# Cross-attention and mixture-of-experts kernel: VectorE's opening order, and two first loads on ScalarE's queue

**Trace summary.** The page is one execution under the profiler, slowest core; times in us unless marked ns, Lnnn a source line. Parts: engine busy times, 40 slices in busy tenths (PEclk is TensorE's granted clock), DMA queues, the critical chain, the costliest instruction groups (busy, mean ns, idle before and its releaser), DMA issues.

```text
span 108.5 us, 1846 instructions
## 1 busy us (share of the span) xinstructions
PE 99.0 (91%) x498; PEld 78.5 (72%) x498; DVE 87.2 (80%) x256; ACT 67.0 (62%) x132; POOL 71.3 (66%) x80
## 2 busy tenths in 40 slices
PE   0498998989799999999999989999999999999990
PEld 0135898957588888888888769888886877888780
DVE  0899759799599999788999997999999628996521
ACT  4004996999929627993794669747822857844420
POOL 1369892549996995589399912967990855893600
PEclk9999999999999999999999999999999999999999
DMA  2899981000000000037661002768710046563002
GB/s 63 250 257 311 310 271 48 0 0 6 0 0 0 3 0 0 18 93 200 208 210 69 0 0 42 249 195 190 237 71 0 12 130 199 208 218 127 4 0 97
DMA packets 7307, 11.65 MB, mean 107 GB/s; under 512 B 1334, under 2 KB 2742, under 8 KB 7296
## 3 DMA queue, kind: packets, MB, share of 16 engines
q1 hardware_dynamic: 7296, 11.53, 35.0%
HBM read 10.38 MB, written 1.15 MB: 106 GB/s over the span
## 4 chain that ended last, share of the span: by engine, by line
PE 35%; DVE 23%; DMA 12%; POOL 8%; SPq 8%; issue 6%; ACT 5%; DVEq 0%; POOLq 0%
SPq L226 7%; DMA routes<-route_dram 7%; PE pU L1049 3%; DMA route_dram<-routeT 3%; DVE pR L789 3%; POOL wL L341 3%; DVE xn L667 3%; PE pU L1054 3%; PE pY L1126 3%; PE pU L1046 3%; PE pY L1120 3%; PE pY L1121 3%; PE pG L1054 3%; PE pG L1046 3%; PE pG L1049 3%
## 5 line engine op out<-in xcount | busy, mean ns | idle before, releaser
L354 POOL TENSOR_TENSOR actL<-act,actH 128x512 fp32r<-128x512 f32 x30 | 38.4, 1293 | 18.7 <-ACT actH L524 14.0
L506 ACT ACTIVATE silu_s<-pG 128x512 f32<-128x512 f32 x32 | 18.7, 597 | 17.7 <-PE pG L1054 17.7
L800 DVE TENSOR_TENSOR act<-pR,routes 128x512 f32<-128x512 f32 x32 | 21.6, 686 | 2.1 <-PE pR L1103 1.1
L789 DVE TENSOR_TENSOR pR<-pU,silu_s 128x512 f32<-128x512 f32 x24 | 16.4, 693 | 5.6 <-PE pU L1054 4.7
L524 ACT CAST actH<-act 128x512 fp32r<-128x512 f32 x30 | 18.0, 616 | 2.7 <-DVE act L800 2.6
L1046 PE MATMUL pU<-xH,wH 128*128 128x512 f32 x32 | 13.3, 415 | 0.4 <-DVE sh_act L779 0.4
L1049 PE MATMUL pU<-xH,wL 128*128 128x512 f32 x32 | 12.6, 395 | 0.6 <-POOL wL L341 0.6
L1049 PE MATMUL pG<-xH,wL 128*128 128x512 f32 x32 | 12.6, 393 | 0.2 <-POOL wL L341 0.2
L1046 PE MATMUL pG<-xH,wH 128*128 128x512 f32 x32 | 12.7, 398 | 0.0
L1054 PE MATMUL pU<-xL,wH 128*128 128x512 f32 x32 | 12.6, 392 | 0.0
L1054 PE MATMUL pG<-xL,wH 128*128 128x512 f32 x32 | 12.6, 392 | 0.0
(11 more groups left out here) (142 smaller groups left out, 200.5 us busy)
## 6 DMA issues: line engine op xcount, KB each, us to landing
routes<-route_dram SPq DMA_DIRECT2D x48, 128.0 KB, 3.0
xs<-in_x SPq DMA_DIRECT2D x3, 256.0 KB, 4.0
out_dram<-xs SPq DMA_DIRECT2D x3, 256.0 KB, 3.3
wraw<-in_w_down SPq DMA_DIRECT2D x1, 512.0 KB, 7.5
cs<-in_ctx_kv SPq DMA_DIRECT2D x1, 462.0 KB
wraw<-in_w_gate SPq DMA_DIRECT2D x1, 384.0 KB, 5.7
wraw<-in_w_up SPq DMA_DIRECT2D x1, 384.0 KB, 8.1
csT<-in_ctx_t SPq DMA_DIRECT2D x2, 154.0 KB, 3.8
```

What stands on the lines that cost most here:

```text
L354: pool.tensor_tensor(actL[:, n % ABUF], act[:, n % FBUF], actH[:, n % ABUF].bitcast(f32), ALU.subtract).then_inc(actL_ok, 1)
L506: a.activation(silu_s[:, n % 2], pG[n % 2][:, :], ACT.Silu).then_inc(silu_ok, 1)
L789: v.tensor_tensor(pR[n % 2][:, :], pU[n % 2][:, :], silu_s[:, n % 2], ALU.mult).then_inc(gated_ok, 1)
L800: v.tensor_tensor(act[:, n % FBUF], pR[n % 2][:, :], routes[:, n % SLOTS], ALU.mult).then_inc(act_ok, 1)
```

**Starting point.**

| what | value |
|---|---|
| time, median of 3 runs | 110.7 us (110.55 to 111.33) |
| the profiled execution: its time, its span | 110.31 us, 108.5 us |
| TensorE (PE) busy | 99.0 us, 91% |
| VectorE (DVE) busy | 87.2 us, 80% |
| GpSimd (POOL) busy | 71.3 us, 66% |
| ScalarE (ACT) busy | 67.0 us, 62% |

**Computes.**

```python
x = x + attn(layernorm(x), ctx, ctx)          # x: 16 x 128 x 128, ctx: 16 x 77 x 128
#   attn: h = einsum('eth,efh->etf', x, w1); a = gelu(h, tanh form); einsum('etf,efh->eth', a, w2)
x = x + moe(layernorm(x), ...)                # 16 experts, the top 2 of each token, width 64
#   shared = (silu(x @ ws_gate) * (x @ ws_up)) @ ws_down
#   scores = sigmoid(x @ gate_w.T); top 2, normalised, times 2.5 -> route
#   g, u   = einsum('th,ehm->etm', x, w_gate), einsum('th,ehm->etm', x, w_up)
#   routed = einsum('te,eth->th', route, einsum('etm,emh->eth', silu(g) * u, w_down))
#   layernorm: (x - mean) / sqrt(var + 1e-5) over the last axis, without weights
```

**Change tried.** The memset of the tile warm is taken out of constants() and becomes VectorE's first instruction; the other three memsets move from behind the first statistics to a place behind the aggregation of group 1. The normalisation of rows 2 and 3, which stood behind the statistics of rows 4 to 11, now stands between the statistics and the aggregation of rows 4 to 7. The loads of identf and of the first part of csT are issued by ScalarE, ahead of its table load, instead of SyncE. TensorE's opening run has 10 products instead of 12.

```diff
--- before.py
+++ after.py
@@ -232,10 +232,8 @@
 
             load_x(0, 2, ld_x[0])
             load_x(2, 4, ld_x[1])
-            sp.dma_start(csT[:, 0:GB, :], ctx_t[:, 0:GB, :]).then_inc(ld_ct0, 16)
             load_x(4, 8, ld_x[2])
             load_x(8, 12, ld_x[3])
-            sp.dma_start(identf[:, :], eye).then_inc(ld_eye, 16)
             sp.dma_start(csT[:, GB:2 * GB, :], ctx_t[:, GB:2 * GB, :]).then_inc(ld_ct[0], 16)
             load_x(12, 16, ld_x[4])
             sp.dma_start(shraw[:, :], ws_gu).then_inc(ld_sh, 16)
@@ -529,6 +527,8 @@
                     a.wait_ge(yt_ps, g)
                 a.copy(yT[:, :], pY[:, :]).then_inc(yT_ok, 1)
 
+            a.dma_start(identf[:, :], eye).then_inc(ld_eye, 16)
+            a.dma_start(csT[:, 0:GB, :], ctx_t[:, 0:GB, :]).then_inc(ld_ct0, 16)
             load_gelu()
             evac0(0)
             evac0(1)
@@ -657,8 +657,10 @@
                 ins.then_inc(dve_seq, 1)
                 v.wait_ge(dve_seq, seq[0])
 
+            def zeros():
+                v.memset(warm[:, :], 0.0).then_inc(warm_in, 1)
+
             def constants():
-                v.memset(warm[:, :], 0.0).then_inc(warm_in, 1)
                 v.memset(route[:, :, :], 0.0)
                 v.memset(score[:, :, E:SC], ABSENT)
                 v.memset(top2[:, :, TOP:MAX8], ABSENT).then_inc(score_pad, 1)
@@ -812,17 +814,18 @@
                 sl = xs[:, g * GB:(g + 1) * GB, :]
                 v.tensor_tensor(sl, pY[:, :].rearrange("s (b h) -> s b h", h=H), sl, ALU.add).then_inc(y_ok, 1)
 
+            zeros()
             ln1_stats(0, 2, 0)
             ln1_aggr(0, 2)
-            constants()
             ln1_stats(2, 4, 1)
             ln1_aggr(2, 4)
             ln1_apply0(0)
             ln1_stats(4, 8, 2)
+            ln1_apply0(1)
             ln1_aggr(4, 8)
+            constants()
             ln1_stats(8, 12, 3)
             ln1_aggr(8, 12)
-            ln1_apply0(1)
             ln1_apply(1)
             ln1_stats(12, 16, 4)
             ln1_aggr(12, 16)
@@ -1153,7 +1156,7 @@
                     pe.matmul(y_last[b][:, 0:H], yT[:, b * S:(b + 1) * S], identf[:, :], start=False,
                               stop=True).then_inc(yt_ps, 1)
 
-            keep_warm(12)
+            keep_warm(10)
             transposes0(0)
             transposes0(1)
             attend0(0)
```

**Forecast.** The opening was taken as bound by VectorE, then a chain of waits through GpSimd's scales, the second norm, ScalarE and the weights' low parts, not TensorE. -0.13 + 0.64 = +0.5 us on 110.7 gave 111.2 us, range 110.2 to 112.5 us.

**Effect.** The kernel now needs 1.0% more time.

The changed kernel takes 112.06 us (median of 4 runs, 111.51 to 112.42) against 110.62 us (the kernel before, now with a fourth run); the ratio is 1.0104, with a 95% interval of 1.0062 to 1.0146. It is slower by about 1%. The profiled execution took 111.99 us, with a span of 110.2 us.

The account below looks back on a forecast made before the run.

Parts of the forecast that it names:

- The memsets: On VectorE before the last first-norm aggregation: normalising starts 0.13 us sooner, 0.64 us of memsets enter the busy stretch, +0.5 us.
- The loads: In the opening: loads land before they are needed on either side, so no term in the sum.
- The early normalisation: Rows 2 and 3 on VectorE: helps the first attention finish sooner, but gives nothing to GpSimd's chain.
- VectorE would come to the first residual without a wait: VectorE waited 0.60 us for the first attention before the residual at 11.58 us; now arrives at about 11.5 us by itself.
- The clock: TensorE, idle for longer after its opening run, may lose its clock; its short products double, costing 1 to 2 us.
- the likeliest case: Whole kernel: 110.7 + 0.5 = 111.2 us, with the possible clock loss left outside the sum.
- The passing-on: TensorE works without a gap after its 28.66 us wait for the weights' low parts; the chain's shift reaches the end in full.

**Why the prediction was right in direction and too small in size.**

The forecast was 111.2 us, 0.5 us slower than before, in a range of 110.2 to 112.5 us, with 0.28 on slower by over 1%. Measured were 112.06 us, 1.44 us slower than before, and 1.04% by the ratio, whose interval (0.62 to 1.46%) reaches to both sides of 1%. The range held it, but the sum had one of four terms: it found a third of the loss, and the rest came from steps that it had put at nothing or left as a risk.

**The main cause.** The opening of this kernel is a chain through VectorE's statistics and GpSimd's scales, and the change makes this chain about 0.9 us longer (first landing of x to the first normalisation of the second norm: 11.15 us before, 12.09 us after). With TensorE kept busy, so that the clock did not fall, but with all else of the change in place, the kernel was still 0.66% slower than before (0.35 to 0.96%), with 12.12 us on that chain. The clock of TensorE is the second cause: about 0.5 us in the traces. In the time it is about 0.4%, which the intervals do not resolve.

**The memsets: right, mechanism and size.** The step was that 0.64 us of memsets leave a place where VectorE would have waited for GpSimd's first scales and enter its busy stretch, for +0.64 - 0.13 us. Moved alone in the kernel before, they lengthened the chain by 0.54 us (11.15 to 11.69) and the time by 0.36% (0.02 to 0.71%). Put back in the changed kernel, they took 0.38 us off it, counted from the statistics of rows 4 to 7 (9.30 to 8.92), and the loss fell from 1.04% to 0.48%, with overlapping intervals. They are the largest single term.

**The loads: wrong.** The step was that loads land before they are needed on either side. With the unit matrix and the first part of csT issued on ScalarE's queue at 0.72 and 1.15 us, VectorE waited 0.85 us for rows 2 and 3 of x, until 4.98 us. With the loads back on SyncE it began on these rows at 4.40 us without a wait, though the first rows had landed 0.36 us later than in the changed kernel. The Trainium skill says, in "DMA: Bandwidth & Descriptors", section "Issuing engines are not separate DMA queues", that transfers from different engines run on the same DMA engines and interleave; the trace agrees, since with two small loads beside the first ones of x VectorE got rows 2 and 3 at 4.98 us and not by 4.40 us. Much of this wait would have been spent waiting for GpSimd's scales anyway; 0.17 us of it (12.09 to 11.92) reached the second norm.

**The early normalisation: judged free, not free.** The step was that it gives nothing to GpSimd's chain. In fact it takes from it: standing ahead of the aggregations of groups 1 and 2, its 0.60 us make the inputs of GpSimd's queue later, and GpSimd began the last scales of the first norm at 12.26 us, 0.35 us after VectorE had them ready. Before, its older work ended just as they came, at about 10.98 us. From the kernel before with the memsets moved alone to the changed kernel, the way from the statistics of rows 4 to 7 to the second norm grew by a further 0.24 us (9.06 to 9.30). With this normalisation put back late in the changed kernel it shrank by 0.15 us; there the second half of the first attention was late and held VectorE by 0.92 us. The time stayed the same within its interval. That VectorE would come to the first residual without a wait was right (at 11.83 us).

The pieces of the chain add up: 0.54 us for the memsets (0.62 us in the busy stretch, less 0.08 us gained where they had stood), 0.16 us for the wait for rows 2 and 3 of x (2.63 to 2.79 us from the landing to the statistics of rows 4 to 7), and 0.24 us for the early normalisation make the 0.94 us measured. The memset of warm adds nothing of its own: moved to the front without the others, it gained the same 0.07 to 0.08 us, since GpSimd's first scales hold VectorE either way. The sum of the prediction had only the first of these terms. Each term is read from single traces.

**The clock: seen as a risk, left out of the likeliest case.** The step was that TensorE might lose its clock after its opening run, at 1 to 2 us. It did lose it, in a later place: TensorE was nearly idle from 11.1 to 12.4 us, waiting for ScalarE's first normalised row, which is late by the same chain; the granted clock went from 1.00 to 0.50 (2.4 to 1.2 GHz) at 13.0 us, and 16 products took 2.80 us instead of 1.91. The price was 0.5 us, not 1 to 2: the second norm came at the same time after the landing at either clock (12.09 and 12.12 us), and only the residual of rows 4 to 7 was held up, 19.01 us against 18.52. With 11 more products of zeros in the gaps the clock stayed at 1.00, and the loss went from 1.04% to 0.66%. The Trainium skill says, in "TensorE: Matmul & The Clock Gate", section "What's actually happening", that "the default state is throttled, and activity releases the throttle"; the durations agree, with starts of the opening products 0.43 us apart and slow products again after the idle stretch, but the recorded clock does not for the opening products, for which it reads 1.00.

**The passing-on: right.** The step was that a shift of this chain reaches the end in full. From the product that waits for GpSimd's low parts to the end, the kernel took 79.84 us before and after, and between 79.80 and 79.92 us with each of the six other sets of edits.

What stays open: the first rows of x landed between 3.09 and 3.82 us in the eight traces: with the loads on SyncE at 3.11, 3.09, 3.10 and 3.72 us, with them on ScalarE's queue at 3.36, 3.36, 3.76 and 3.82 us. I took it for scatter and counted from the landing; 0.25 us of the 1.70 us by which the changed kernel's product starts later is this. But all four traces with the loads on ScalarE's queue lie above three of the other four, so these loads may hold up the first rows of x as well, and then cost more than the 0.16 us above; eight traces do not settle it. Nor was it tried whether the earlier start of the opening run or its 10 products instead of 12 matter more for the clock.

**What to carry to other kernels.**

An instruction that fills a wait costs nothing where it stands; before it is moved, look at what its engine would do without it. Here 0.64 us of memsets stood in the shadow of GpSimd's first scales; moved alone into the busy stretch they cost 0.62 us there and gave back 0.08 us where they had stood. Work brought forward on one engine is paid by all that stands behind it, also on the engine that it feeds, so follow both queues to the join that ends last. A load moved to a second queue to issue it sooner can hold up the load that is needed first. And where landings differ between traces, a gain must be looked for behind the place of the edit: 0.16 and 0.17 us of what two edits seemed to gain here lay ahead of it.

**What was unexpected in the hardware.**

The granted clock as recorded does not always tell how fast TensorE works. In the kernel before, the record reads 1.00 from the first microsecond, while the opening products start 0.43 us apart. With the loads back on SyncE it read 1.00 throughout, while 16 products took 2.91 us at 14.81 us, longer than the 2.80 us of the changed kernel with a recorded 0.50. The durations of equal products (1.91 against 2.80 us) were the safer sign.

An opening run of fixed length did not give a fixed state. Six kernels open with ten products from 1.17 us on; these took 4.45 us in five of the traces and 4.21 us in one. The 8 products of the first attention that followed took 1.35 us in two of them, and 1.82 to 1.96 us in the other four. The stretch between the two was not the same in all six, so that it is not shown whether the run or what followed it made the difference.
